# Four graph layers on one core: index lookups interleaved with hop 1's gather, part of layer 2 moved into hop 1, the rest chained through SBUF

**Trace summary.** The page is one execution under the profiler, slowest core; times in us unless marked ns, Lnnn a source line. Parts: engine busy times, 40 slices in busy tenths (PEclk is TensorE's granted clock), DMA queues, the critical chain, the costliest instruction groups (busy, mean ns, idle before and its releaser), DMA issues.

```text
span 3430.5 us, 51701 instructions
## 1 busy us (share of the span) xinstructions
PE 2370.6 (69%) x15196; PEld 1940.9 (57%) x15196; DVE 2166.2 (63%) x4696; ACT 1722.1 (50%) x4382; POOL 2095.5 (61%) x1992
## 2 busy tenths in 40 slices
PE   0898999979990799955888389675477981233353
PEld 0666666657770577744777267554477981232343
DVE  2677777766770666544999377775577765833364
ACT  0355555536770577734776289664366652522241
POOL 5577777776777777027781377501777006877776
PEclk9999999989995899977999699997799995555565
DMA  4577777747561576435997389875699974722220
GB/s 42 152 194 189 185 195 190 185 124 159 207 206 26 179 213 208 147 101 180 313 301 244 114 282 314 293 241 175 218 329 303 308 253 125 244 73 76 74 84 28
DMA packets 462947, 640.84 MB, mean 187 GB/s; under 512 B 115986, under 2 KB 205556, under 8 KB 462670
## 3 DMA queue, kind: packets, MB, share of 16 engines
q1 hardware_dynamic: 399182, 534.65, 48.6%
q0 software_dynamic: 63488, 102.89, 13.0%
HBM read 359.59 MB, written 281.22 MB: 187 GB/s over the span
## 4 chain that ended last, share of the span: by engine, by line
POOL 24%; PE 23%; DVE 17%; issue 16%; ACT 9%; DMA 8%; SPq 3%; DVEq 0%; POOLq 0%; ACTq 0%
POOL gat L935 13%; POOL src_row L918 6%; PE psum L1130 5%; PE psum L1115 5%; DVE xst L1765 5%; PE psum L1098 4%; POOL out L948 4%; DMA own<-table_g 3%; ACT hT L1400 3%; DVE ss L1756 3%; PE psum L1097 2%; DMA own<-table_x 2%; PE psum L1134 1%; ACT lnv L1359 1%; SPq L653 1%
## 5 line engine op out<-in xcount | busy, mean ns | idle before, releaser
L935 POOL DMA_INDIRECT gat<-table_g,src_row x588 | 657.3, 1118 | 190.9 <-issue 176.5
L1130 PEld LDWEIGHTS psum<-w2r,hT 128*128 128x128 f32 x3528 | 445.4, 193 | 120.0 <-issue 116.7
L1098 PE MATMUL psum<-sel,gat 128*128 128x128 f32 x1960 | 362.3, 311 | 201.6 <-issue 97.6
L935 POOL DMA_INDIRECT gat<-table_x,src_row x392 | 419.2, 1069 | 134.6 <-issue 117.7
L1508 ACT ACTIVATE hT<-psum,bcol 128x512 f32<-128x512 f32 x441 | 302.3, 688 | 332.0 <-PE psum L1115 315.8
L1130 PE MATMUL psum<-w2r,hT 128*128 128x132 f32 x3528 | 451.3, 279 | 1.1 <-ACT hT L1508 1.1
L1115 PE MATMUL psum<-xT,w 128*128 128x512 f32 x882 | 436.5, 604 | 2.5 <-ACT xT L1493 1.9
L1098 PEld LDWEIGHTS psum<-sel,gat 128*128 128x128 f32 x1960 | 307.8, 222 | 226.3 <-issue 205.5
L1440 ACT ACTIVATE sq<-yr 128x512 f32<-128x512 f32 x441 | 276.7, 632 | 281.9 <-DVE yr L1916 277.8
L1841 DVE TENSOR_REDUCE ss<-sq 128x4 f32<-128x512 f32 x441 | 296.3, 677 | 80.7 <-ACT sq L1440 77.2
L1461 ACT COPY gst<-psum 128x528 f32<-128x528 f32 x392 | 232.7, 596 | 142.5 <-PE psum L1130 82.2
(11 more groups left out here) (358 smaller groups left out, 5418.3 us busy)
## 6 DMA issues: line engine op xcount, KB each, us to landing
xin<-table_x SPq DMA_DIRECT2D x539, 264.0 KB, 4.0
table_x<-xst SPq DMA_DIRECT2D x441, 264.0 KB
table_g<-gst SPq DMA_DIRECT2D x392, 264.0 KB
own<-table_x SPq DMA_DIRECT2D x98, 264.0 KB, 3.9
own<-table_g SPq DMA_DIRECT2D x98, 264.0 KB, 4.7
xin<-in_x SPq DMA_DIRECT2D x97, 256.0 KB, 3.8
out<-xst SPq DMA_DIRECT2D x97, 256.0 KB
sel<-sel_d SPq DMA_DIRECT2D x245, 64.0 KB
```

Of the source, the lines that this page charges most:

```text
L935: nc.gpsimd.indirect_dma_start(out=gat[:, gm(c) + u, :], out_offset=None, in_=table[GATHER[k]], in_offset=at_row(src_row, MR * c + u)).the ...
L1098: last = mm(o, gat[:, gm(c) + u, 0:P], chosen[:, u, :], start=k not in OWN_SUMS, stop=True)
L1130: last = mm(o, a, W2R[layer[kind]][:, half, :], start=half == 0, stop=half == nh - 1)
```

**Old kernel.**

- time, median of 3 runs: 3435.56 us (3434.84 to 3437.67)
- profiled execution: time, span: 3432.26 us, 3430.5 us
- TensorE / VectorE / ScalarE / GpSimd busy: 69% / 63% / 50% / 61%
- mean DMA rate over the span: 187 GB/s (359.59 MB read, 281.22 MB written)
- fix rows stored (start of the last store before the next window): 768, 1516, about 1925, about 2378, 2847 us

**Computes.**

```python
edge_index = jnp.stack([src, dst])
x = _layernorm(x + _L0_gnn_ref(x, edge_attr_128, src, dst, ...))   # segment sum, then a two-layer MLP
x = _layernorm(x + _L1_gnn_ref(x, edge_index, ...))   # two attention hops, 128 -> 256 -> 128, self-loops
x = _layernorm(x + _L2_gnn_ref(x, edge_index, ...))   # two attention hops, 128 -> 128 -> 128, self-loops
x = _layernorm(x + _L3_gnn_ref(x, edge_index, ...))   # one hop, 4 heads of 32, no self-loops

def _gat_layer(x, src, dst, W, a_src, a_dst, b, n_nodes):
    h = x @ W
    e = leaky_relu((h @ a_src)[src] + (h @ a_dst)[dst], 0.2)
    w = exp(e - segment_max(e, dst)[dst])
    alpha = w / segment_sum(w, dst)[dst]
    return segment_sum(alpha[:, None] * h[src], dst) + b
```

**Change tried.**

- Lookups: the loop over all tiles ahead of hop 1 becomes a function; hop 1's gather of macro c is issued with the lookup of macro c + 3 ahead of it.
- D2: 45 of the 98 macros run in H1, behind all D1. Their x3 goes to a table `dense_x3`.
- The other 53 are a new kind, DF: 22 in H2, 31 in H3. DF leaves x3 in its SBUF slot (`xst`, now 6 slots), stores only g3, and 11 slots later two followers read that slot: D3F (g5) and DOF (result). Two DF are at least 3 slots apart.
- The first 21 D3 of H4 share their loaded rows with a result job, DOS; 24 more D3 follow; H5 has 24 DO in place of 38.
- Dense jobs ahead of the first group: `LEAD` + `SECOND` of each hop.
- x3 of edge rows is put in the table of x1; `joins` moves into another tile's space.

```diff
-D2_SPLIT, D3_SPLIT, OUT_SPLIT = 49, 28, 60
+D2_SPLIT, DF_SPLIT, OUT_SPLIT = 45, 67, 21
-DEPTH, AHEAD_OF_POST = 16, 9
+DEPTH, AHEAD_OF_POST, FOLLOW, APART = 16, 9, 11, 3
+LEAD, SECOND = {1: 68, 2: 6, 3: 6, 4: 28, 5: 24}, {1: 9, 2: 4, 3: 4, 4: 8, 5: 0}
-XIN, OWN, XST, GST, S8, G4 = 10, 4, 4, 3, 4, 2
+XIN, OWN, XST, GST, S8, G4 = 10, 4, 6, 3, 4, 2
...
+def window_jobs(k, dense):
+
+    out, rest, carried = list(dense[:LEAD[k]]), dense[LEAD[k]:], []
+    at = SECOND[k]
+    spans = [0] + [max(GROUPS[g - 1], 6) for g in range(1, len(GROUPS))]
     for g, size in enumerate(GROUPS):
-        upto = round(len(dense) * sum(spans[:g + 1]) / sum(spans))
-        between = (in_blocks if k == 5 else mixed_evenly)(carried, dense[at:upto])
-        at = upto
+        upto = at + round((len(rest) - at) * sum(spans[:g + 1]) / sum(spans)) if g else at
+        between = mixed_evenly(carried, rest[0 if g == 0 else done:upto])
+        done = upto
         after = between[-AHEAD_OF_POST:]
         out += between[:len(between) - len(after)] + [("G", g)] + after + [("-", 0)] * (AHEAD_OF_POST - len(after))
         carried = [(f"P{k}", c) for c in range(GROUP_AT[g], GROUP_AT[g + 1])]
-    return out + carried
+    return with_followers(out + carried)
+
+
+def with_followers(jobs):
+
+    out, pending, todo, last = [], [], list(jobs), -APART
+    while todo or pending:
+        if pending and pending[0][0] <= len(out):
+            c = pending.pop(0)[1]
+            out += [("D3F", c), ("DOF", c)]
+        elif todo and (todo[0][0] != "DF" or len(out) - last >= APART):
+            if todo[0][0] == "DF":
+                last = len(out)
+                pending.append((last + FOLLOW, todo[0][1]))
+            out.append(todo.pop(0))
+        else:
+            out.append(("-", 0))
+    return out
...
-    dense = {1: [("D1", c) for c in nodes],
-             2: [("D2", c) for c in nodes[:D2_SPLIT]],
-             3: [("D2", c) for c in nodes[D2_SPLIT:]] + [(kind, c) for c in nodes[:D3_SPLIT] for kind in ("D3", "DO")],
-             4: [(kind, c) for c in nodes[D3_SPLIT:OUT_SPLIT] for kind in ("D3", "DO")]
-             + [("D3", c) for c in nodes[OUT_SPLIT:]],
-             5: [("DO", c) for c in nodes[OUT_SPLIT:]]}
+    dense = {1: [("D1", c) for c in nodes] + [("D2", c) for c in nodes[:D2_SPLIT]],
+             2: [("DF", c) for c in nodes[D2_SPLIT:DF_SPLIT]],
+             3: [("DF", c) for c in nodes[DF_SPLIT:]],
+             4: [(kind, c) for c in nodes[:OUT_SPLIT] for kind in ("D3", "DOS")]
+             + [("D3", c) for c in nodes[OUT_SPLIT:D2_SPLIT]],
+             5: [("DO", c) for c in nodes[OUT_SPLIT:D2_SPLIT]]}
...
+        def rows_in(eng, name, j):
+
+            ring, owner = plan.source.get((name, j), ("xin", j))
+            if ring == "xst":
+                wait(eng, S["n"], plan.seen(name, "n", owner))
+                return xrows(plan.slot(name, "xst", owner))
+            filled(eng, name, "xin", owner)
+            return rows132(plan.slot(name, "xin", owner))
...
-            for c in range(EDGE_MACROS):
+
+            def look_up(c):
                 if c >= 4:
                     pool.wait_ge(look[c % 4], 16 * MR * (c // 4))
                 for t in range(MR * c, MR * c + MR):
                     nc.gpsimd.indirect_dma_start(out=src_row[:, t:t + 1], out_offset=None, in_=node_map,
                                                  in_offset=at_row(src_i, t)).then_inc(look[c % 4], 16)
-            for i in range(4):
-                pool.wait_ge(look[i], 16 * MR * len(range(i, EDGE_MACROS, 4)))
...
                     for c in at(0):
+                        if k == 1:
+                            for ahead in range(c and c + 3, min(c + 4, EDGE_MACROS)):
+                                look_up(ahead)
+                            pool.wait_ge(look[c % 4], 16 * MR * (c // 4 + 1))
                         gather(c)
```

More of the change, by code:

```diff
@@ L40, in __init__ @@
         self.ring_size, self.ring_total, self.ring_at, self.ring_old = {}, {}, {}, {}
-        self.use = {}
+        self.use, self.source, self.readers = {}, {}, {}
     def stage(self, name, jobs, steps, rings=(), lags=None):
@@ L48, in done_in_order @@
         def done_in_order(per, behind):
-            turn = [(j + behind.get(kind, 0), j) for j, (kind, c) in enumerate(jobs) if per.get(kind, 0)]
+            turn = [(j + behind.get(kind, 0), j) for j, (kind, c) in enumerate(jobs) if kind in per]
             return [j for slot, j in sorted(turn)]
@@ L69, in stage, with rows_from @@
                 users.append(j)
+    def rows_from(self, name, j, ring, owner, step):
+        self.source[name, j] = (ring, owner)
+        self.readers.setdefault((name, ring, owner), []).append((step, j))
     def share(self, name, ring, size, phases):
@@ L117 @@
 GT = MR * max(GROUPS)
-D2_SPLIT, D3_SPLIT, OUT_SPLIT = 49, 28, 60
+D2_SPLIT, DF_SPLIT, OUT_SPLIT = 45, 67, 21
 SCATTER_LAG = 28
 OWN_SUMS = (2, 4)
-DEPTH, AHEAD_OF_POST = 16, 9
+DEPTH, AHEAD_OF_POST, FOLLOW, APART = 16, 9, 11, 3
+LEAD, SECOND = {1: 68, 2: 6, 3: 6, 4: 28, 5: 24}, {1: 9, 2: 4, 3: 4, 4: 8, 5: 0}
 D_F, D_INDEX, D_WT, D_VCOL, D_R, D_LAST = 4, 6, 7, 8, 9, 10
 PE_LAST = 9
-XIN, OWN, XST, GST, S8, G4 = 10, 4, 4, 3, 4, 2
+XIN, OWN, XST, GST, S8, G4 = 10, 4, 6, 3, 4, 2
 NX, NH, NYR, NOUT = 5, 3, 6, 4
 EDGE_KINDS = tuple(f"P{k}" for k in range(1, 6))
-HIDDEN = ("D1", "D2", "P1", "P3")
-T_LAG = {kind: 2 for kind in ("D1", "D2", "D3") + EDGE_KINDS}
+HIDDEN = ("D1", "D2", "DF", "P1", "P3")
+RESULT = ("DO", "DOF", "DOS")
+T_LAG = {kind: 2 for kind in ("D1", "D2", "DF", "D3", "D3F") + EDGE_KINDS}
 X_LAG = {kind: 3 for kind in T_LAG}
@@ L133 @@
 Y_LAG = {kind: 6 if kind in HIDDEN else 4 for kind in T_LAG}
-E_LAG = {kind: Y_LAG[kind] + 1 for kind in HIDDEN + ("D3",)}
-A_LAG = {"D1": E_LAG["D1"] + 1, "D2": E_LAG["D2"] + 1, "DO": 2, **{p: Y_LAG[p] + 1 for p in ("P2", "P4", "P5")}}
+E_LAG = {kind: Y_LAG[kind] + 1 for kind in HIDDEN + ("D3", "D3F")}
+A_LAG = {**{kind: E_LAG[kind] + 1 for kind in ("D1", "D2", "DF")}, **{kind: 2 for kind in RESULT}, **{p: Y_LAG[p] + 1 for p in ("P2", "P4", "P5")}}
 Q_LAG = {kind: lag + 1 for kind, lag in A_LAG.items()}
@@ L139 @@
 N_LAG = {kind: lag + 4 for kind, lag in A_LAG.items()}
-X_STORE_LAG = {kind: N_LAG[kind] + 1 for kind in ("D1", "D2", "DO", "P2", "P4")}
+X_STORE_LAG = {kind: N_LAG[kind] + 1 for kind in ("D1", "D2", "P2", "P4") + RESULT}
 G_STORE_LAG = {kind: lag + 1 for kind, lag in E_LAG.items()}
@@ L148 @@
             y2=Y2_LAG, e4=E4_LAG, gd={}, ga={}, gp={})
-HALVES = {"D1": 2, "P1": 2, "D2": 1, "P3": 1}
+HALVES = {"D1": 2, "P1": 2, "D2": 1, "DF": 1, "P3": 1}
 DVE_XT = ("D1", "D3")
@@ L242, in make_plan @@
         plan.chain(f"pre{k}", pre_marks(k))
-        jobs = window_jobs(k, dense[k], 160 if k == 1 else 0)
+        jobs = window_jobs(k, dense[k])
+        for j, (kind, c) in enumerate(jobs):
+            if kind == "DOS":
+                plan.rows_from(name, j, "xin", jobs.index(("D3", c)), "aw")
+            elif kind in ("D3F", "DOF"):
+                plan.rows_from(name, j, "xst", jobs.index(("DF", c)), "t" if kind == "D3F" else "aw")
         kinds = {kind for kind, c in jobs}
@@ L249, in make_plan @@
         steps = dict(gd=per("G", G=len(GD)), ga=per("G", G=len(GA)), gp=per("G", G=len(GP)),
-                     c=per(post), sf=per(post), ht=per(post), t=per(*T_LAG), x=per("D2", *EDGE_KINDS), xd=per(*DVE_XT),
+                     c=per(post), sf=per(post), ht=per(post), t=per(*T_LAG), x=per("D2", "DF", "D3F", *EDGE_KINDS), xd=per(*DVE_XT),
                      h=per(*HALVES, **HALVES), g=per(*HALVES, **HALVES), y=per(*T_LAG),
@@ L254, in make_plan @@
         rings = [("gat", 4, {post: MR}), ("s8in", S8, per(post)),
-                 ("xin", XIN, per("D1", "D2", "D3", "DO", "P2", "P4", "P5")),
-                 ("xst", XST, per(*X_STORE_LAG), N_LAG)]
+                 ("xin", XIN, per("D1", "D2", "DF", "D3", "DO", "P2", "P4", "P5")),
+                 ("xst", XST, per(*X_STORE_LAG, "DF", DF=0), N_LAG)]
         if k < 5:
@@ L286 @@
 RELEASE = {
-    "xin": {"D3": ("t",), **{kind: ("aw",) for kind in ("DO", "P2", "P4", "P5")}, "D1": ("aw", "t"), "D2": ("aw", "t")},
+    "xin": {"D3": ("t",), **{kind: ("aw",) for kind in ("DO", "P2", "P4", "P5")}, "D1": ("aw", "t"), "D2": ("aw", "t"),
+            "DF": ("aw", "t")},
     "own": {p: ("t",) if int(p[1]) in OWN_SUMS else ("c",) for p in EDGE_KINDS},
@@ L335, in dram @@
             return nc.dram_tensor(name, shape, dt, kind="Internal").ap()
-        table = {n: dram(f"table_{n}", (NODE_ROWS + SLOTS, ROW)) for n in ("x1", "g2", "x2", "g3", "x3", "g5")}
+        table = {n: dram(f"table_{n}", (NODE_ROWS + SLOTS, ROW)) for n in ("x1", "g2", "x2", "g3", "g5")}
+        table["x3"] = table["x1"]
+        dense_x3 = dram("dense_x3", (D2_SPLIT * MACRO, ROW))
         node_map = dram("node_map", (NODE_ROWS, 1), I32)
@@ L374, in build @@
```

(53 more changed lines are left out.)

**After the run.** Change in run time: -4.5%.

The changed kernel takes 3281.57 us (3277.64 to 3284.83) against 3435.2 us: ratio 0.9552, interval 0.9536 to 0.9569, 154 us less. Its profiled execution has a span of 3275.8 us. A hop runs from the start of the last store of fix rows ahead of it to that of the next (before: 769.2, 1516.9, 1927.2, 2380.0 and 2846.5 us; the list of such stores in the part on the profile before is up to 2.2 us off), hop 5 to the end.

| hop | 1 | 2 | 3 | 4 | 5 |
|---|---|---|---|---|---|
| before | 747.7 | 410.3 | 452.8 | 466.5 | 584.0 |
| after | 740.9 | 409.9 | 397.1 | 395.9 | 567.7 |
| difference | -6.8 | -0.4 | -55.7 | -70.6 | -16.3 |

What follows compares the result with a forecast made beforehand. TensorE was taken to bound hop 1, traffic and engine work hops 2 to 4, GpSimd's gather and scatter hop 5. 3435.6 - 10 - 165 gave about 3260 us, range 3190 to 3345.

Steps and rivals of the forecast that it cites:

- Hop 1: forecast -10 us: Hop 1, where TensorE sets the end: closed idle time and added layer-2 jobs nearly cancel, so it ends 10 us earlier.
- the 103 us gap: Hop 1: TensorE idles 103 us while GpSimd runs the lookups; interleaving brings first rows early and should close this.
- 80 to 100 us for the 45 D2: Hop 1: the 45 layer-2 jobs moved in cost TensorE an estimated 1.8 to 2.2 us each.
- Hops 2 to 4: forecast -165 us: Hops 2 to 4 together: 165 us less, placed between what the engines save and what traffic alone would give.
- the bound from traffic: Hops 2 to 4: 23% of their 334 MB goes away, which by traffic alone would give -310 us.
- the engines' saving: Hops 2 to 4: TensorE, VectorE and ScalarE each lose an estimated 80 to 100 us of work.
- Hop 5: forecast unchanged: Hop 5 keeps its time because GpSimd's gather and scatter fill it, 441 of 584 us busy.
- The way to the other side: Engines stall behind late followers, hops 2 and 3 save nothing, hop 1 grows 30 us: 3465 us; slower had chance 0.06.

**Why the prediction was right in its sum, and which of its steps failed.**

**The main cause.** The change saves 154 us because two parts of it work together: the lookups are interleaved with hop 1's gather, and 45 layer-2 jobs (D2) move into hop 1. There they fill time in which TensorE would wait for the gather; in hops 2 and 3 they would stand behind it. With only these 45 put back into hops 2 and 3 the kernel took 3409.5 us against 3281.57: hop 1 won 25 us, hops 2 and 3 lost 150 us. They are that cheap in hop 1 only with the lookups interleaved: with the lookups put back in front, and the jobs left in hop 1, it took 3399.16 us, and the 45 jobs cost hop 1 100 us in place of 25. The interleaving alone gave 39 us (3398.97 against 3438.1). Each of the two undoings leaves 29 to 39 us of the gain. No run had these two parts without the chained jobs, so it is not shown that they give all of the 154 us by themselves; the traffic that chaining saves was worth 18 us.

**The total.** Forecast was 3260 us in a range of 3190 to 3345; it is 3281.57. Part of that is luck: hops 2 to 4 gave 38 us less than forecast, and hop 5 and the stretch ahead of hop 1 gave 21 us that were not forecast.

**Hop 1: forecast -10 us, measured -6.8.** The prediction had TensorE set the hop's end, let the 103 us gap close and charged 80 to 100 us for the 45 D2. For the whole change this is what the traces show. TensorE's wait of 104 us for the scores of the first group is gone, and its busy time grows by 96.5 us, 2.1 us per D2. Hop 1 up to its last 20 us, before and after:

```profile
769.00:1497.00 728.00, 616.02 (x3770) 469.41 (x3770) 430.45 (x983) 439.92 (x954) 454.30 (x437) 0.92 0.55 166
```

```profile
765.00:1485.00 720.00, 712.50 (x4400) 546.00 (x4400) 513.83 (x1119) 550.45 (x1225) 455.56 (x437) 0.99 0.72 219
```

The two terms hold only as a pair. With the lookups interleaved and nothing else, the gap closed too, but hop 1 won 34 us: GpSimd still issues 392 transfers, the last gather starts at 1369 us (1366.6 before), and TensorE waits 67.8 us at the scores of three later groups. Early first rows do not make the last one early. That wait is the room into which the D2 go: behind interleaved lookups they lengthen the hop by 27 us (740.9 against 713.7), 0.6 us each, though TensorE works 2.1 us on each. With the lookups in front they lengthen it by 2.2 us each.

**Hops 2 to 4: forecast -165 us, measured -126.7.** The step that failed is the bound from traffic. 23% less traffic was taken to be worth up to 310 us, and the forecast was put between that and the engines' saving of 80 to 100 us each. TensorE, VectorE and ScalarE did save 71, 86 and 75 us. But with 43 MB of the traffic put back and the jobs unchanged, hops 2 and 3 moved 236 and 253 GB/s again and took 5.6 and 4.7 us longer, the whole kernel 18 us. High GB/s went with long hops in the trace before, but it did not set them.

**What set them.** Each of these hops is the gather that GpSimd issues and what is left of the list behind it. In us from the start of the hop to the start of its last gather, and from there to the hop's end:

| kernel | hop 2 | hop 3 | hop 4 |
|---|---|---|---|
| before | 292.2 + 118.1 | 279.5 + 173.3 | 267.2 + 199.3 |
| changed | 286.8 + 123.1 | 268.6 + 128.5 | 274.2 + 121.7 |
| changed, traffic put back | 288.3 + 127.2 | 267.5 + 134.3 | 276.5 + 121.7 |
| changed, 45 D2 back in hops 2 and 3 | 290.3 + 186.3 | 273.8 + 206.7 | 273.6 + 126.2 |
| changed, no chained jobs in hops 2 and 3 | 289.1 + 88.5 | 259.1 + 80.3 | 274.9 + 122.5 |

The first part lies between 259 and 292 us whatever is on the list. The second goes from 80 us without dense jobs to 207 us, and it holds 117 of the 127 us that the change won. Hops 3 and 4 behind the last gather, before and after; the first number behind an x counts TensorE's matmuls:

```profile
2208.00:2380.00 172.00, 118.62 (x736) 95.59 (x735) 120.24 (x242) 97.38 (x250) 1.03 (x2) 0.90 0.66 217
...
2648.00:2846.00 198.00, 172.77 (x1424) 165.04 (x1422) 128.85 (x257) 115.85 (x349) 5.79 (x6) 0.95 0.78 262
```

```profile
2185.00:2312.00 127.00, 97.31 (x577) 74.65 (x574) 82.14 (x167) 84.32 (x215) 1.00 (x1) 0.89 0.48 156
```

```profile
2586.00:2708.00 122.00, 98.48 (x786) 93.37 (x784) 77.41 (x163) 70.31 (x229) 7.32 (x7) 0.91 0.65 217
```

The matmuls fall from 736 to 577 and from 1424 to 786. The edge jobs that the list holds there are the same, so by this reading it is dense jobs that are gone. Fewer dense jobs in the hop are one reason: hop 3 lost 18 D2 and gained three each of the other two, and won 56 us; hop 4 lost 25 D3 and 11 result jobs and won 71 us, and with its 21 shared loads put back it took only 2.7 us more. The other is the new order: in hop 4, 36 of 66 dense jobs come ahead of the first group, before it was 15 of 102. No run separates the two. So the price of a job depends on the room that is left: 45 D2 beside the chained jobs cost hops 2 and 3 3.3 us each, while the 49 D2 of hop 2 before left it only 33 us above the changed kernel's hop 2 without any dense work (410.3 against 377.6), 0.7 us each.

**What chaining brings by itself.** The kernel with the D2 put back (3409.5 us) and the one with the interleaved lookups alone (3398.97 us) differ by the chained and shared jobs and the new order of the lists. Hops 2 and 3 have 90 us more in the first (957.1 against 867.2), hops 4 and 5 76 us less (972.4 against 1048.0). In this comparison chaining only moved D3 and result jobs from the later hops to the earlier ones. Whether another order of the list would make it pay was not tried.

**Hop 5: forecast unchanged, measured -16.3 us.** The prediction kept this hop as it was because GpSimd's gather and scatter fill it. They do, but the step that failed is that they would take the same time: GpSimd was busy for 425.4 us in place of 441.5 with the same transfers. Its scatter, count, min/median/max, first and last start, before and after:

```profile
L948 POOL DMA_INDIRECT out<-own,scat_i x196: 980/985/2531, 3025.6 to 3408.0; - x196
```

```profile
L998 POOL DMA_INDIRECT out<-own,scat_i x196: 977/984/2548, 2872.4 to 3253.4; - x196
```

Counted from the start of the hop, the first scatter comes at 164.3 us against 179.1, so nearly all of the gain lies in the 116 gathers ahead of it. Before, these ran beside 38 result jobs, now beside 24. The gathers were slowest there: a mean of 1308 ns from 2930 to 3000 us before, where the DMA engines moved 238 GB/s and VectorE was busy for 53 of the 70 us; 987 ns from 2790 to 2860 us after, with 95 GB/s and 34 us. Every kernel with 38 result jobs took 584 us for hop 5, every one with 24 took 568 to 573. That the result jobs slow the gathers is the likely cause. Whether by their transfers, by their VectorE work or by their new place in the list is open: no run varied one of these alone.

**The way to the other side.** The prediction feared that engines would stall behind the chained jobs' followers in hops 2 and 3, and that hop 1 would grow by 30 us. Neither came: hop 2 kept its time, hops 1 and 3 became shorter.

**What to carry to other kernels.**

When an engine stands idle for a wait, ask when the last of the awaited items comes, not the first: with the lookups interleaved alone the gather started 236 us earlier and hop 1 won 34 us, since the issuing engine's list ended where it did. Then put work of other stages into the room that is left; the same job cost 0.6 us there and 3.3 us on top of full lists in hops 2 and 3. Split a stage at its last gather: the part behind it told which work set its length. Do not call a stage at a high DMA share bound by traffic before putting traffic back has cost time.

**What the runs showed of the hardware.**

A four-byte lookup takes GpSimd nearly as long as a gather of 528-byte rows: means of 999 ns and 1069 ns for 128 rows before, each with 0.3 us of issue ahead. Interleaved, the lookups took 1051 ns in the mean, and the same 392 transfers ended 3 us earlier than the two lists in sequence. The Trainium skill says of such transfers (Perfetto Trace Analysis, DMA Instruction — SWDGE (GPSIMD)) that the profiler's end marks the end of descriptor generation and not of the data's movement; this case's trace agrees: in hops 1 to 4 before half of the gather records last 0.95 us or less, while the fix rows that GpSimd stores in the same way, with records of 1.0 to 1.8 us, landed 2.1 to 6.4 us after issue.

TensorE's granted clock fell to 0.50 in the gap, in which it was busy for 0.57 of 103 us, and was 1.00 over the same stretch when the gap was filled. 0.50 is its level of 1.2 GHz, 1.00 that of 2.4 GHz.
